# Ternary feed-forward weights: the last step of the rounding as a sign on ScalarE instead of a clip on VectorE and a subtraction on GpSimd

### What does this kernel compute?

```python
def weight_quant(w):                       # w_gate, w_up (2048, 512), w_down (512, 2048)
    scale = jnp.clip(jnp.mean(jnp.abs(w)), EPS)
    q = jnp.clip(jnp.round(w / scale), -1.0, 1.0) * scale
    return w + jax.lax.stop_gradient(q - w)

def h_bitlinear(x, w):
    xq = act_quant(fwht(x))                # 8 bits per token, after a Hadamard rotation
    return jnp.einsum('bsh,oh->bso', xq, weight_quant(w))

gate = h_bitlinear(hidden_states, w_gate)
up = h_bitlinear(hidden_states, w_up)
return h_bitlinear(jax.nn.silu(gate) * up, w_down)
```

### What was edited?

The sign of the rounded quotient replaces clip and subtraction. `pool_round` stays as it is, in place in `f_raw`; ScalarE then computes Sign(f_raw - MAGIC) with the bias `minus` and writes the bf16 result. The absolute values of `act_sum`, which nobody reads, now go into the piece's place in `f_int_all` instead of `f_dump`, and its wait for its own earlier sums is gone. The positions of sums, rounds, signs and scale totals in the loop are new, the reload of a buffer follows the sign, and `LATE` covers eight pieces: their rounds are all in the loop on GpSimd, and their signs stand at the head of ScalarE's second block.

```diff
-LATE = PIECES - 4
+LATE = PIECES - 8
...
-            MISC_AT.update({9: ("total", 0), 32: ("total", 1), 50: ("total", 2)})
+            MISC_AT.update({-3: ("total", 0), 22: ("total", 1), 46: ("total", 2)})
...
-            SUM_AT = {p - 1 if p < 10 else 2 * p - 1 if p < 18 else 2 * p + 2: p for p in range(PIECES)}
-            ROUND_AT = {2 * p + (11, 18, 20)[p // FPW]: p for p in range(LATE)}
+            SUMS = (*range(-AHEAD, -AHEAD + 8), 2, 4, 6, 8, 11, 13, 15, 17, 20, 22, 31, 33, 36, 38, 41, 43)
+            ROUNDS = (-2, -1, 4, 5, 7, 8, 10, 12, 24, 26, 29, 31, 34, 36, 39, 41, 47, 49, 51, 53, 55, 57, 59, 61)
+            SIGNS = (0, 2, 5, 7, 9, 10, 12, 14, 26, 28, 30, 32, 35, 37, 40, 42)
+            SUM_AT = {n: p for p, n in enumerate(SUMS)}
+            ROUND_AT = {n: p for p, n in enumerate(ROUNDS)}
+            SIGN_AT = {n: p for p, n in enumerate(SIGNS)}
...
             def act_sum(act, p):
                 act.wait_ge(E(f"f_in{p % RING}"), 16 * (p // RING + 1))
-                if p - 1 > 0:
-                    act.wait_ge(E("f_abs"), p - 1)
-                act.activation(f_dump[:, p % 2], f_raw[:, p % RING, :], ACT.Abs, accum_out=f_abs[:, p:p + 1]).then_inc(E("f_abs"), 1)
+                act.activation(f_int_all[:, p, :], f_raw[:, p % RING, :], ACT.Abs, accum_out=f_abs[:, p:p + 1]).then_inc(E("f_abs"), 1)
...
-            def dve_clip(dve, p):
-
-                dve.wait_ge(E("f_round"), p + 1)
-                dve.tensor_scalar(f_raw[:, p % RING, :], f_raw[:, p % RING, :], MAGIC - 1.0, MAGIC + 1.0,
-                                  ALU.max, ALU.min).then_inc(E("f_clip"), 1)
-
-            def pool_int(pool, p):
-                pool.wait_ge(E("f_clip"), p + 1)
-                pool.tensor_scalar(f_int_all[:, p, :], f_raw[:, p % RING, :], 1.0, -MAGIC, ALU.mult, ALU.add).then_inc(E("f_int"), 1)
+            def act_sign(act, p):
+
+                act.wait_ge(E("f_round"), p + 1)
+                act.activation(f_int_all[:, p, :], f_raw[:, p % RING, :], ACT.Sign, bias=minus[:]).then_inc(E("f_int"), 1)
...
-                        if n - 2 in ROUND_AT and ROUND_AT[n - 2] + RING < PIECES:
-                            sp_piece(sp, ROUND_AT[n - 2] + RING)
+                        if n - 1 in SIGN_AT and SIGN_AT[n - 1] + RING < PIECES:
+                            sp_piece(sp, SIGN_AT[n - 1] + RING)
...
-                        if n + 1 in ROUND_AT:
-                            pool_round(pool, ROUND_AT[n + 1])
-                        if n - 1 in ROUND_AT:
-                            pool_int(pool, ROUND_AT[n - 1])
+                        if n in ROUND_AT:
+                            pool_round(pool, ROUND_AT[n])
...
                         if n in SUM_AT:
                             act_sum(act, SUM_AT[n])
+                        if n in SIGN_AT:
+                            act_sign(act, SIGN_AT[n])
...
-                        if n in ROUND_AT:
-                            dve_clip(dve, ROUND_AT[n])
...
                 def _(pool):
-                    for p in range(LATE, PIECES):
-                        pool_round(pool, p)
                     pool_split_rest(pool, 3, CQ)
                     pool_split_low(pool, 3, CQ)
                     for t in range(QT):
                         pool_rstd(pool, t, 0)
-                    for p in range(LATE, PIECES):
-                        pool_int(pool, p)
...
                 def _(act):
+                    for p in range(LATE, PIECES):
+                        act_sign(act, p)
                     act.wait_ge(E("ctx_rtb_row"), 1)
...
-                    for p in range(LATE, PIECES):
-                        dve_clip(dve, p)
```

### What does the profiler show before the change?

How to read it: one execution, slowest core, us unless ns; L and a number is a source line. 1 busy time by engine, 2 the same in 40 slices (tenths; PEclk the granted TensorE clock), 3 DMA queues, 4 the chain that set the end, 5 groups by cost and what they waited for, 6 DMA issues and landing times. The chain is left out here.

```text
span 296.6 us, 3202 instructions; the slowest of 8 cores (283.0 to 296.6 us)
## 1 busy us (share of the span) xinstructions
PE 212.2 (72%) x1028; PEld 98.9 (33%) x1028; DVE 212.5 (72%) x392; ACT 123.4 (42%) x227; POOL 114.1 (38%) x105
## 2 busy tenths in 40 slices
PE   0007969566789787787958599467796799986592
PEld 0001133152333233322513253022344688573230
DVE  2679997998956896697599558886886254148754
ACT  2000563634869852597266753030022344341300
POOL 5493133724641696552657545520350000000301
PEclk9999997969957686797597779987799799999768
DMA  5999996841464277446524240000000013400001
GB/s 151 295 319 311 345 295 138 230 86 23 150 112 105 39 195 196 147 107 156 165 93 147 67 144 0 1 0 2 0 0 0 0 38 106 124 19 0 1 0 71
DMA packets 20752, 32.45 MB, mean 109 GB/s; under 512 B 2556, under 2 KB 11644, under 8 KB 20736
## 3 DMA queue, kind: packets, MB, share of 16 engines
q1 hardware_dynamic: 20736, 32.25, 38.5%
HBM read 24.85 MB, written 0.52 MB: 86 GB/s over the span
## 5 line engine op out<-in xcount | busy, mean ns | idle before, releaser
L480 DVE TENSOR_REDUCE neg_max<-banks 128x1 f32<-128x512 f32 x64 | 42.2, 679 | 8.9 <-PE banks L474 8.8
L530 ACT ACTIVATE probs<-banks 128x512 f32<-128x512 f32 x64 | 36.8, 600 | 23.2 <-PE banks L519 22.7
L600 POOL TENSOR_SCALAR f_raw<-f_raw,f_rec 128x1024 f32<-128x1024 f32 x24 | 30.7, 1284 | 12.8 <-DVE f_rec L595 7.3
L611 POOL TENSOR_SCALAR f_int_all<-f_raw 128x1024 bf16<-128x1024 f32 x24 | 26.1, 1093 | 21.8 <-DVE f_raw L606 21.8
L519 PE MATMUL banks<-q_st,k_st 99*128 99x256 bf16 x128 | 29.5, 325 | 5.0 <-ACT probs L530 2.9
L474 PE MATMUL banks<-k_st,q_st 96*128 96x512 bf16 x64 | 28.3, 450 | 5.9 <-DVE neg_max L480 4.4
L581 ACT ACTIVATE f_dump<-f_raw 128x1024 bf16<-128x1024 f32 x24 | 25.5, 1062 | 6.0 <-DMA f_raw<-in_ffn_dram 6.0
L543 PE MATMUL banks<-probs,v_st 128*32 128x256 f32 x256 | 24.3, 457 | 0.6 <-ACT pv_sb L551 0.4
L606 DVE TENSOR_SCALAR f_raw<-f_raw 128x1024 f32<-128x1024 f32 x24 | 21.3, 898 | 2.1 <-POOL f_raw L600 2.0
L1073 POOL TENSOR_TENSOR f_raw<-f_raw,mul_row 128x1024 f32<-128x1024 f32 x1 | 2.3, 2341 | 52.8 <-ACT mul_row L1240 52.8
L1043 PE MATMUL banks<-w_int_q 128*128 128x512 bf16 x82 | 20.9, 407 | 0.0
(11 more groups left out here) (270 smaller groups left out, 419.7 us busy)
## 6 DMA issues: line engine op xcount, KB each, us to landing
f_raw<-in_ffn_dram SPq DMA_DIRECT2D x24, 512.0 KB, 5.0
k_st<-k_terms SPq DMA_DIRECT2D x32, 96.0 KB, 2.7
f_raw<-f_raw SPq DMA_DIRECT2D x16, 128.0 KB
q_st<-q_terms SPq DMA_DIRECT2D x32, 48.0 KB, 2.2
f_int_all<-in_xT_dram SPq DMA_DIRECT2D x4, 256.0 KB, 4.8
f_int_all<-in_q_dram SPq DMA_DIRECT2D x1, 1024.0 KB, 9.4
f_int_all<-in_qT_dram SPq DMA_DIRECT2D x1, 1024.0 KB, 12.8
f_int_all<-in_k_dram SPq DMA_DIRECT2D x1, 1024.0 KB, 13.8
```

Source lines behind the costliest of these rows:

```text
L480: dve.tensor_reduce(neg_max[:, g % 2, tile:tile + 1], s_bank[m % 3], AX.X, ALU.max, negate=True).then_inc(E("max"), 1)
L530: act.activation(probs[:, kt, 2 * jp:2 * jp + 2, :], st_bank[n % 3].rearrange("p (a t) -> p a t", t=TQ), ACT.Exp).then_inc(E("exp"), 1)
L600: pool.tensor_scalar(f_raw[:, p % RING, :], f_raw[:, p % RING, :], f_rec[:, p // FPW:p // FPW + 1], MAGIC, ALU.mult, ALU.add).then_inc(E(" ...
L611: pool.tensor_scalar(f_int_all[:, p, :], f_raw[:, p % RING, :], 1.0, -MAGIC, ALU.mult, ALU.add).then_inc(E("f_int"), 1)
```

### How fast was the old version?

| | us |
|---|---|
| time, median of 3 runs | 299.69 (298.59 to 301.53) |
| profiled execution, slowest core | 296.6 |
| spans of the 8 cores in it | 283.0 to 296.6 |
| TensorE busy | 212.2 (72%) |
| VectorE busy | 212.5 (72%) |
| ScalarE busy | 123.4 (42%) |
| GpSimd busy | 114.1 (38%) |

### What was expected?

No single engine was taken to fill the loop; the step in which one engine makes the others wait costs time. Sum: +2 - 7 - 2.5 = -7.5 us, 299.7 to 292 us, range 284 to 300.

### Did it help?

The kernel now needs 2.9% more time.

The changed kernel took 309.26 us (median of 4 runs, 306.24 to 312.63), the kernel before 299.67 us beside it: a ratio of 1.029, 95% interval 1.020 to 1.037. It is slower. On a second chip, where the experiments ran, the ratio was 1.046 (1.034 to 1.057). All busy times did what the diff says: VectorE 212.5 to 196.3 us, GpSimd 114.1 to 84.2, ScalarE 123.4 to 147.6.

The account below looks back on a forecast made before the run.

Parts of the forecast that it names:

- Step 1: In the loop behind 104 us: VectorE loses about 14 us of clips, half of which reaches the end, 7 us saved.
- Step 2: Head of the loop: eight sums put ahead of it and the first eight signs make exponentials about 2 us late.
- Step 3: Behind the loop: moving the last GpSimd roundings into the loop, away from small VectorE operations, gives back about 2.5 us.
- Step 4: Behind the loop: the 8 late signs, about 8 us, fit into the 11.46 us that ScalarE idles there.
- The rival that was named: In the loop: ScalarE sets the step, exponentials come late, TensorE waits, its clock drops; about 306 us, slower by over 1%: 0.08.

### Why was the prediction wrong?

**The outcome.** The forecast was 292 us, 7.5 us faster; measured were 309.26 us for 299.67, ratio 1.029. The main cause: without the clips and the subtractions between them, GpSimd's roundings are no longer in step with the loop. As soon as a scale is known they run in bursts (six in 6.87 us), and with the new places of the scales and roundings in the loop these bursts lie across the four small VectorE operations per head group that TensorE waits for. Four operations then take up to 4.2 us, where they took 0.8 to 2.1 in the kernel before (mean of the cores). With GpSimd held until these are over, and no work left out, the changed kernel took 298.3 us instead of 306.7 on the same chip, and TensorE's wait for them fell from 12.4 to 3.3 us. Two smaller causes stand beside it, at the head of the loop and behind it (steps 2 and 4): of the 14.6 us by which the span from first to last instruction grew on the mean of the cores, 6.7 lie ahead of the first exponential, 6.3 in the loop from there and about 1.6 behind it.

**Step 1, "half of VectorE's 14 us reach the end: 7 us saved" in the loop.** This is the step that failed. The loop from first to last exponential went from 93.6 to 99.9 us (mean of the cores) instead of getting 7 shorter. Half was a guess at how much freed time counts. It treated the clip as load alone and missed its second role: the subtraction of each piece waited for the clip at its step, 20.5 us in all, and that paced GpSimd. Nor is freed VectorE time worth half of itself where the bursts do little harm. With clip and subtraction swapped for the sign and every place in the loop left as it was, the loop took 94.8 us, no less than before; TensorE's wait for a copy that ScalarE makes, among its signs, had grown from 1.1 to 7.0 us. With the bursts held back in the changed kernel the loop took 91.6 us, 2.0 less than before; only with GpSimd's roundings cut to 16 columns, so that its work was gone too, did it take 84.7. The 14 us were also misread: 19 of the 20 clips, 16.4 us, lay behind 104 us, which would have made the forecast only rosier. The conflict itself stood in the prediction, in operations on 128x4 elements that took 0.98 to 1.05 us beside GpSimd's roundings and 0.15 without; it was applied behind the loop and not within it. The Trainium skill, page "SBUF — State Buffer", section "Who interferes with whom", says that VectorE and GpSimd share one pair of ports and that whoever gets it first blocks the other for a whole instruction. It names casts and tensor_scalar, when their operands allow a two-port mode, and tensor_tensor with both inputs in SBUF, as users of it, and tensor_reduce as never one on this chip. The traces agree: the links took 1.05 to 1.10 us beside 1.12 us roundings, the row maxima (reductions, here from PSUM) 679 ns on average before and 682 after.

**Step 2, "about 2 us late" for the eight sums ahead of step 0.** The sign was right and the size wrong: the first exponential came 6.7 us later (80.6 to 87.3 us), and with these sums cut to 16 columns it came at 81.3 us (86.6 in the changed kernel on that chip) and the end 6.5 us sooner. The share of busy time, 26.02 us of 34, said that ScalarE had 8 us free, but ScalarE's queue is in order, and TensorE's products for V waited 4.7 to 5.5 us for copies that stood behind the sums.

**Step 3, "gives back about 2.5 us" behind the loop.** Right: with the last roundings moved into the loop three small operations fell from 0.98, 1.05 and 0.99 to 0.17, 0.16 and 0.16 us.

**Step 4, "the 8 late signs, about 8 us, fit" into ScalarE's 11.46 idle us.** Wrong. More than half of that idle time (6.0 us) lies ahead of the point where all engines enter the second block; the signs were placed behind it. In the kernel before the row is made 5.4 us after the block's first operation (187.86 to 193.30); the signs take 8.42 us from its start. VectorE waited 4.97 us. With them cut to 16 columns the whole was 4.7 us faster, and the stretch from the block's start to the output projection 10.9 us instead of 15.9. Steps 3 and 4 together were to give 2.5 us and cost 1.6.

**The rival that was named,** ScalarE setting the step with TensorE waiting for exponentials, at 306 us, came near the time, but that was luck: the mechanism was another. In the changed kernel TensorE waited 0 to 0.5 us for exponentials, where it was 0.9 to 2.9 before. ScalarE's load has a part: the 16 signs of the loop cut short gave 4.0 us, but the slow steps 8 to 16 of the loop stayed as slow (17.0 us, 16.1 with the signs whole). TensorE's granted clock did fall, from 0.84 to 0.76 in the window from 104 to 182 us (mean of the cores); on the second chip it was 0.80 there, with the same waits.

**The swap as such costs nothing on balance, and brings nothing.** With the sign in the clip's old place and all else where it was the kernel took 292.29 us for 292.66 (ratio 0.999, 0.996 to 1.003). GpSimd's roundings ran in bursts there too, up to eight in 8.77 us, but they hit only one of the eight groups of small operations hard, which took 3.9 us. So the lost pacing does harm together with the new places, not by itself.

**What stays open.** How the rest is split between the reloads ahead of the small `nm_T` transfers (TensorE waited 5.2 us for these, 2.0 before) and ScalarE's queue was not tried by itself. What keeps steps 8 to 16 slow is open too: 8.9 us before, 16.1 in the changed kernel, still 15.2 with the roundings held and 13.2 with them short. Nor was a full version of the kernel that keeps the 9 us of the short roundings.

### What carries over to other kernels?

An operation that is removed may have been pacing another engine: ask what waited for it, and where that engine's work will now run. GpSimd work in SBUF next to a chain of tiny VectorE operations cost about one GpSimd instruction per link here, so hold GpSimd with a semaphore until such a chain is over, or place its bursts elsewhere. Idle time of an in-order engine can be used only where the new work stands in its queue: check what stands behind it, and on which side of a meeting of all engines it lies.

### What did the runs show of the hardware?

- VectorE operations on 128x8 elements took 0.17 us alone and 1.05 to 1.10 us beside a 128x1024 rounding on GpSimd; one cast, beside the 4.51 us GpSimd operation, took up to 3.48 us. The reductions from PSUM on VectorE were untouched (679 and 682 ns on average; the 30 of them that ran beside GpSimd work took 683).
- Sign on ScalarE, 128x1024 f32 to bf16, took 1.15 us; over 16 columns 0.31 us. Between Exp and Sign no table load shows in the trace, which has two of them elsewhere, 1.28 us each, in both kernels.
- The small transfer `nm_T` (6 KB) was late behind weight pieces of 512 KB: issued 0.5 and 1.1 us behind two of them, it released TensorE 4.2 to 7.4 us after its issue, with waits of up to 6.1 us; with no piece ahead of it, in the kernel before, 2.2 to 2.6 us after its issue.
